# Two attention blocks on 1x1 convolutions: channels on the partitions from load to store, without layout transposes of x and x1

### Which function is being tuned?

```python
h = group_norm(x, gn_scale, gn_bias)              # 32 groups of 4 channels, over tokens and group
q = h @ wq + bq ; k = h @ wk + bk ; v = h @ wv + bv
attn = softmax(q @ k.T * 128 ** -0.5, axis=-1)    # 256 x 256 for each batch
x1 = (attn @ v) @ wo + bo + x
q, k, v = split_heads(x1 @ w_qkv + b_qkv)         # 8 heads of 16
q = softmax(q, axis=-1)                           # over the 16 channels of a head
k = softmax(k, axis=-2)                           # over the 256 tokens
context = einsum('nelk,neld->nekd', k, v)
out = einsum('nekd,nelk->neld', context, q)       # heads put together again
y = x1 + (out @ w_out + b_out) * sigmoid(gamma) + beta
```

### What does the change do?

The host hands x over as (channel, batch, token), the weights already transposed where that is wanted and packed into three tensors, the vectors as columns of one tensor, and turns the output (batch, channel, token) back. In the kernel, xT_all is loaded directly, the attention product has vals as its fixed operand and gives x1 with channels on the partitions, and so does the last product for y. The weight transposes and the transposes of x and x1 are gone; those of the probabilities, of k and of q stay. The division by the sum of the probabilities is done on the probabilities before their transposes (GpSimd for seven batches, VectorE for batch 0), the sum being taken by the exponential. The low part of x1 is made on GpSimd. Group statistics are gathered by one product of spread channel statistics, with eps added in by another. The fill matmuls are 9 where there were 28, the batches go in another order, and each batch has PSUM banks of its own choice instead of one bank per purpose.

```diff
+VECTORS = ["L0_conv_gn_scale", "L0_conv_gn_bias", "L0_conv_bq", "L0_conv_bv", "L0_conv_bo", "L1_conv_b_qkv",
+           "L1_conv_b_out", "L1_conv_gamma", "L1_conv_beta", "L0_conv_bk"]
...
+        STAT_SETS = [(0, 1), (1, 2), (2, 4), (4, 6), (6, 8)]
...
+                sp.dma_start(xT_all[:, a:z, :], xT[:, a:z, :]).then_inc(x_in[n], 16)
...
+            def normal_probs(b):
+                for j in range(J):
+                    p = pool.tensor_scalar(probs[:, b, j, :], probs[:, b, j, :], s_inv[:, b, j:j + 1], None, ALU.mult)
+                p.then_inc(pn_pool, 1)
+
+            def x1T_low(b):
+                pool.tensor_tensor(x1T_lo[:, b, :], x1T[:, b, :], x1T_hi[:, b, :].bitcast(F32),
+                                   ALU.subtract).then_inc(x1T_lo_ready, 1)
+
+            def x1_plus_bias(b):
+                pool.tensor_scalar(y_all[:, b, :], x1T[:, b, :], y_bias[:, :], None, ALU.add).then_inc(x1b_ready, 1)
...
-            def xT_copy(b):
-                after(act, stats_ready, b)
-                act.activation(xT_all[:, b, :], xT_ps(b), ACT.Copy).then_inc(xT_copied, 1)
...
             def s_exp(b):
                 for j in range(J):
+                    e = act.activation(probs[:, b, j, :], full(S_PS[b])[:, j, :], ACT.Exp, bias=neg_smax[:, b, j:j + 1],
+                                       accum_out=s_sum[:, b, j:j + 1])
...
+            def spread_stats(n):
+                a, z = STAT_SETS[n]
+                dve.tensor_tensor(spread[:, a:z, :, :], stats[:, a:z, :].unsqueeze(2).to_broadcast([P, z - a, GC, 6]),
+                                  place[:, :].unsqueeze(1).unsqueeze(3).to_broadcast([P, z - a, GC, 6]),
+                                  ALU.mult).then_inc(spread_ready, 1)
+
+            def group_stats(n):
+                a, z = STAT_SETS[n]
+                for b in range(a, z):
+                    first = (b - a) * GC * 6
+                    g = dve.bn_aggr(mv[:, b, :], banks[GATHER_PS[n]][:, first:first + GC * 6])
+                g.then_inc(mv_ready, 1)
...
+                dve.scalar_tensor_tensor(out=hT[:, b, :], in0=xT_all[:, b, :], scalar=mv[:, b, 0:1],
+                                         in1=gn_a[:, b:b + 1].to_broadcast([P, L]), op0=ALU.subtract,
+                                         op1=ALU.mult).then_inc(h_ready, 1)
...
+            def x1_sum(b):
+                dve.scalar_tensor_tensor(out=x1T[:, b, :], in0=wide(ATT_PS[b]), scalar=v_bias[:, :], in1=xT_all[:, b, :],
+                                         op0=ALU.add, op1=ALU.add).then_inc(x1T_ready, 1)
...
+            def gather(n):
+                a, z = STAT_SETS[n]
+                pe.matmul(banks[GATHER_PS[n]][:, 0:(z - a) * GC * 6], same_group[:, :],
+                          spread[:, a:z, :, :].rearrange("p b s k -> p (b s k)"), start=False, stop=True).then_inc(gather_done, 1)
...
             def att_product(b):
-                after(pe, val_ready, b)
-                after(pe, pT_ready, b)
-                for j in range(J):
-                    for k in range(J):
-                        m = pe.matmul(att_ps[:, j, :], probsT[:, b % RING, k, j * P:(j + 1) * P], vals[:, b, k, :],
-                                      start=(k == 0), stop=(k == J - 1))
+                for k in range(J):
+                    m = pe.matmul(wide(ATT_PS[b]), vals[:, b, k, :], probsT[:, b, k, :], start=(k == 0), stop=(k == J - 1))
                 m.then_inc(att_done, 1)
-
-            def x1_transposes(b):
-                after(pe, x1_ready, b)
-                for j in range(J):
-                    t = pe.transpose(x1T_ps[:, j * P:(j + 1) * P], x1[:, b, j * C:(j + 1) * C], ident[:, :])
-                t.then_inc(x1T_done, 1)
...
             def y_product(b):
-                after(pe, m_ready, b)
-                after(pe, qT_ready, b)
-                for j in range(J):
-                    m = pe.matmul(y_ps[:, j * C:(j + 1) * C], qT[:, b, j * P:(j + 1) * P], m_s[:, b, :],
-                                  start=True, stop=True)
-                m.then_inc(y_done, 1)
+                pe.matmul(wide(Y_PS[b]), m_s[:, b, :], qT[:, b, :], start=True, stop=True).then_inc(y_done, 1)
...
+        "in_x": ins["x"].reshape(B, H * W, C).transpose(2, 0, 1),
...
+    return np.ascontiguousarray(r.results[0]["out_y"].transpose(0, 2, 1).reshape(B, H, W, C))
```

More of the change, by code:

```diff
@@ L49, in build @@
[L49 to L54, removed]
+        same_group = sb("same_group", [P, P])
+        same_head = sb("same_head", [P, P])
+        place = sb("place", [P, GC])
+        neg_half = sb("neg_half", [P, J])
+        added_eps = sb("added_eps", [P, J, GC, J, 3])
@@ L59, in build @@
[L59 to L63, removed]
+        a_full = sb("a_full", [P, C])
         a_hi = sb("a_hi", [P, C], F32R)
         a_lo = sb("a_lo", [P, C], F32R)
-        fold = sb("fold", [P, 2])
-        a_bias = sb("a_bias", [P, 1])
@@ L68, in build @@
         wvo = sb("wvo", [P, C])
[L69 to L82, removed]
+        bq_scaled, a_bias, v_bias, sig_e, sig_d, sig, y_bias0, y_bias = (
+            sb(n, [P, 1]) for n in ("bq_scaled", "a_bias", "v_bias", "sig_e", "sig_d", "sig", "y_bias0", "y_bias"))
@@ L127, in build @@
[L127 to L138, removed]
@@ L196, in grouped, with wide, square, col @@
+        REST_PS = 7
+        def wide(n):
+            return banks[n][:, 0:L]
+        def square(n):
+            return banks[n][:, 0:C]
+        def col(n):
+            return banks[n][:, 0:1]
+        def pairs(n):
+            return banks[n][:, 0:J * C].rearrange("p (j c) -> p j c", j=J)
+        def full(n):
+            return banks[n][:, :].rearrange("p (j l) -> p j l", j=J)
+        def both(n):
+            return banks[n][:, :].rearrange("p (j a c) -> p j a c", j=J, a=2)
         def grouped(t):
@@ L238, in _, with squares @@
         def _(pool):
-            def square(t, side, first, signal):
+            def squares(t, side, first, signal):
                 v = t[:, :].rearrange("p (g s) -> p g s", s=side)
@@ new lines, in _ @@
+            normal_probs(6)
+            pool.wait_ge(x1T_hi_ready, 3)
+            x1T_low(4)
+            pool.wait_ge(qmax_ready, 2)
+            q_shift(0)
+            x1_plus_bias(4)
+            pool.wait_ge(x1T_ready, 4)
+            x1_plus_bias(3)
+            pool.wait_ge(s_inv_ready, 8)
+            normal_probs(7)
+            pool.wait_ge(x1T_hi_ready, 4)
+            x1T_low(3)
+            q_normal(1)
+            pool.wait_ge(x1T_hi_ready, 5)
+            x1T_low(2)
+            pool.wait_ge(qmax_ready, 3)
@@ new lines, in _ @@
+            pool.wait_ge(x1T_hi_ready, 8)
+            x1T_low(7)
+            pool.wait_ge(qmax_ready, 4)
+            q_shift(3)
+            x1_plus_bias(7)
+            pool.wait_ge(qmax_ready, 5)
+            q_shift(6)
+            pool.wait_ge(qinv_ready, 4)
+            q_normal(3)
+            pool.wait_ge(qmax_ready, 6)
+            q_shift(5)
+            pool.wait_ge(qmax_ready, 7)
+            q_shift(7)
+            pool.wait_ge(qinv_ready, 5)
+            q_normal(6)
+            pool.wait_ge(qinv_ready, 6)
@@ new lines, in _ @@
+            s_exp(1)
+            act.wait_ge(h_ready, 5)
+            h_high(4)
+            act.wait_ge(u_done, 3)
+            u_high(3)
+            act.wait_ge(smax_ready, 2)
+            s_exp(0)
+            h_high(5)
+            act.wait_ge(u_done, 4)
+            u_high(2)
+            act.wait_ge(u_done, 5)
+            u_high(4)
+            act.wait_ge(h_ready, 8)
+            h_high(6)
+            val_copy(4)
+            val_copy(5)
+            act.wait_ge(pT_done, 1)
+            pT_copy(1)
@@ new lines, in _ @@
+            val_copy(7)
+            act.wait_ge(smax_ready, 3)
+            s_exp(3)
+            act.wait_ge(u_done, 6)
+            u_high(5)
+            pT_copy(0)
+            act.wait_ge(smax_ready, 4)
+            s_exp(4)
+            act.wait_ge(smax_ready, 5)
+            s_exp(2)
+            act.wait_ge(val_done, 8)
+            val_copy(6)
+            act.wait_ge(x1T_ready, 1)
+            x1T_high(1)
+            h_high(7)
+            u_high(6)
+            act.wait_ge(pT_done, 4)
@@ new lines, in _ @@
+            act.wait_ge(qb_ready, 1)
+            v_copy(1)
+            act.wait_ge(x1T_ready, 3)
+            x1T_high(4)
+            act.wait_ge(qsh_ready, 1)
+            q_exp(1)
+            act.wait_ge(qb_ready, 2)
+            v_copy(0)
+            act.wait_ge(smax_ready, 8)
+            s_exp(7)
+            act.wait_ge(pT_done, 6)
+            pT_copy(6)
+            act.wait_ge(x1T_ready, 4)
+            x1T_high(3)
+            k_exp_t(0)
+            act.wait_ge(kmax_ready, 2)
+            k_exp_t(4)
@@ new lines, in _ @@
+            act.wait_ge(x1T_ready, 5)
+            x1T_high(2)
+            act.wait_ge(pT_done, 7)
+            pT_copy(5)
+            act.wait_ge(qsh_ready, 2)
+            q_exp(0)
+            act.wait_ge(pT_done, 8)
+            pT_copy(7)
```

(342 more changed lines are left out.)

1276 lines of the change are left out of this document (485 added, 791 removed).

### Where does the old version spend its time?

The page is one execution under the profiler, slowest core; times in us unless marked ns, Lnnn a source line. Parts: engine busy times, 40 slices in busy tenths (PEclk is TensorE's granted clock), DMA queues, the critical chain, the costliest instruction groups (busy, mean ns, idle before and its releaser), DMA issues.

```text
span 63.8 us, 1497 instructions
## 1 busy us (share of the span) xinstructions
PE 57.5 (90%) x473; PEld 55.9 (88%) x473; DVE 48.6 (76%) x161; ACT 43.5 (68%) x129; POOL 35.2 (55%) x65
## 2 busy tenths in 40 slices
PE   2999699997997999999999999999999999999630
PEld 2998599986996999999999999999999999998420
DVE  1007759989999987979889998598999699887220
ACT  0366059865978798894779899397579797686400
POOL 4880063658479569668492474980756334369000
PEclk9999999999999999999999999999999999999997
DMA  0865874700000000000000000020020100202222
GB/s 0 231 201 121 258 239 106 35 5 0 0 0 15 0 5 0 0 0 10 0 5 0 0 0 0 0 82 10 0 82 26 56 0 0 82 0 82 98 82 82
DMA packets 4568, 3.05 MB, mean 48 GB/s; under 512 B 1104, under 2 KB 4560, under 8 KB 4560
## 3 DMA queue, kind: packets, MB, share of 16 engines
q1 hardware_dynamic: 3984, 2.69, 15.6%
q10 hardware_dynamic: 576, 0.26, 1.5%
HBM read 1.90 MB, written 1.05 MB: 46 GB/s over the span
## 4 chain that ended last, share of the span: by engine, by line
PE 74%; DVE 16%; issue 4%; ACT 2%; ACTq 0%; DVEq 0%
PE bank L976 10%; PE bank L935 8%; PE bank L937 7%; PE bank L936 7%; PE bank L1030 6%; PE bank L874 6%; PE bank L1012 6%; DVE hT L661 5%; PE bank L967 5%; PE bank L952 3%; PE bank L1018 3%; PE bank L1005 3%; PE bank L983 3%; PE bank L1023 2%; PE bank L881 2%
## 5 line engine op out<-in xcount | busy, mean ns | idle before, releaser
L320 POOL TENSOR_TENSOR q<-q,q_inv 128x256 f32<-128x256 f32 x8 | 5.0, 622 | 6.5 <-DVE q_inv L720 6.3
L976 PE MATMUL bank<-vals,probsT 128*128 128x129 f32 x64 | 8.4, 274 | 0.0
L874 PE MATMUL bank<-rest 128*128 128x256 f32 (+1 forms) x28 | 7.1, 376 | 1.3 <-DVE rest L733 1.3
L976 PEld LDWEIGHTS bank<-vals,probsT 128*128 128x128 f32 x64 | 7.8, 191 | 0.0
L304 POOL TENSOR_TENSOR hT_lo<-hT,hT_hi 128x256 fp32r<-128x256 f32 x7 | 5.1, 734 | 4.8 <-ACT hT_hi L428 4.3
L315 POOL TENSOR_TENSOR q<-q,q_max 128x256 f32<-128x256 f32 x8 | 5.0, 621 | 4.8 <-DVE q_max L712 4.8
L439 ACT ACTIVATE probs<-bank,neg_smax 128x256 f32<-128x256 f32 x16 | 6.7, 479 | 0.2 <-DVE neg_smax L678 0.2
L874 PEld LDWEIGHTS bank<-rest 128*128 128x128 f32 x28 | 5.2, 254 | 1.3 <-DVE rest L733 1.3
L597 DVE BATCH_NORM_STATS2 stats<-bank 128x6 f32<-128x256 f32 x8 | 3.2, 423 | 4.0 <-PE bank L881 4.0
L326 POOL TENSOR_TENSOR y_all<-x,y_bias 128x256 f32<-128x256 f32 x8 | 5.8, 731 | 0.6 <-DVE y_bias L654 0.6
L952 PE MATMUL bank<-wvo,hT 128*128 128x128 f32 x32 | 5.1, 282 | 1.0 <-DVE hT L661 1.0
(11 more groups left out here) (129 smaller groups left out, 200.5 us busy)
## 6 DMA issues: line engine op xcount, KB each, us to landing
out_y<-y_all SPq DMA_DIRECT2D x8, 128.0 KB, 1.7
x_all<-in_x SPq DMA_DIRECT2D x3, 256.0 KB, 4.0
x_all<-in_x SPq DMA_DIRECT2D x2, 128.0 KB, 2.5
w<-in_L_conv_w_qkv SPq DMA_DIRECT2D x1, 192.0 KB, 4.3
wq_s<-in_L_conv_wq ACTq DMA_DIRECT2D x1, 64.0 KB, 2.6
wk_s<-in_L_conv_wk ACTq DMA_DIRECT2D x1, 64.0 KB, 2.7
wv_s<-in_L_conv_wv ACTq DMA_DIRECT2D x1, 64.0 KB, 3.6
wo_s<-in_L_conv_wo ACTq DMA_DIRECT2D x1, 64.0 KB, 3.7
```

The source lines that it names most:

```text
L320: pool.tensor_tensor(grouped(q[:, b, :]), grouped(q[:, b, :]), over_heads(q_inv[:, b, :]), ALU.mult).then_inc(q_ready, 1)
L874: pe.matmul(rest_ps[:, 0:width], rest[:, 0:P], rest[:, 0:width], start=True, stop=True)
L976: m = pe.matmul(att_ps[:, j, :], probsT[:, b % RING, k, j * P:(j + 1) * P], vals[:, b, k, :], start=(k == 0), stop=(k == J - 1))
```

### How long did it take before?

| | before |
|---|---|
| time, median of 2 runs | 65.41 us (65.16 to 65.67) |
| the profiled execution: its time, its span | 65.49 us, 63.8 us |
| mean granted TensorE clock | 0.993 of full speed |
| PE busy | 57.5 us (90%), 473 instructions |
| PE weight load busy | 55.9 us (88%) |
| VectorE busy | 48.6 us (76%), 161 instructions |
| ScalarE busy | 43.5 us (68%), 129 instructions |
| GpSimd busy | 35.2 us (55%), 65 instructions |
| chain that ended last | PE 74%, VectorE 16%, issue 4%, ScalarE 2% |

### What did the forecast say?

TensorE was taken to bound the kernel after the front: 3.5 us removed, less 0.5 not recovered, plus 1.5 for the front, less 1 for gaps, gave 3.5 to 4 us gained, 61.7 us, range 59.3 to 64.3.

### What happened to the run time?

The kernel now needs 8.1% more time.

The changed kernel takes 70.92 us (median of 11 executions, 70.45 to 73.02) against 65.56 us before (65.16 to 66.05): a ratio of 1.081, 95% interval 1.076 to 1.085. It is slower by 5.4 us, where 61.7 us and a gain were forecast. The profiled execution took 71.17 us with a span of 69.4 us.

What follows compares the result with a forecast made beforehand.

Steps and rivals of the forecast that it cites:

- TensorE sets the time, so count its work.: Past the front, TensorE, busy all of 30 to 50 us, bounds; removed transposes save 3.5 us over eight batches.
- GpSimd gains about 12 us (estimate at 0.4 to 0.7 us an operation): Probability divisions and x1T_lo on GpSimd add about 12 us; x plus bias leaves, 5.8 us: near 41 of some 60.
- About 1 us of new gaps on TensorE: In each batch's chain, the added GpSimd steps cost TensorE about 1 us of new gaps in all.
- The strongest rival named in the prediction: GpSimd becomes pacer between exp and transposes, TensorE's front at half clock: 4 to 5 us gaps, 66.0 us; no separate chance.
- The first hT about 2 us earlier, the rest of the front following by 1 to 1.5 us: In the front, lighter group statistics bring first hT, at 9.77 us, about 2 us earlier; the rest 1 to 1.5.

Runs made afterwards that it cites:

- GpSimd relieved: Changed kernel with GpSimd's divisions as TENSOR_TENSOR with the column broadcast and x1 plus y_bias on ScalarE, no added fill; 65.41 us, ratio to before 1.005.
- the two-input form on GpSimd: Changed kernel with GpSimd's 22 multiplications and additions by a column written as TENSOR_TENSOR, column broadcast; 66.27 us, ratio to before 1.016.
- GpSimd relieved and the fill at the start: Changed kernel, broadcast-column divisions, y_bias on ScalarE, 15 fill matmuls at the start instead of 9, 12 more between narrow products; 62.97, 67.68, 63.4, 67.31 us.

### Why was the prediction wrong?

**The main cause.** The change made GpSimd, which runs its queue in order, the engine that sets the time from 25 to 50 us. It was forecast at about 41 us of work and has 49.4 (35.2 before), and it is busy for 19.9 us of the 20 between 30 and 50, while TensorE falls from 20 to 14.9. With the same instructions written in a form that takes 0.64 us instead of 0.94 on GpSimd, and nothing else changed, the kernel took 66.3 instead of 70.9 us; with the divisions in that form and x1 plus y_bias moved to ScalarE, it took 65.4 us, equal to the kernel before within its interval (ratio 0.997 to 1.013). So of the 9.2 us between the forecast (61.7) and the measurement (70.9), GpSimd's load is 5.5 us, 4.65 of them by the form alone; the other 3.7 us show up in the front, as far as one profiled execution tells.

**TensorE sets the time, so count its work.** Right for the kernel before, and applied to the kernel after without asking again who would be first. The transposes of x and x1 did go, and their worth is visible only when GpSimd is out of the way: with GpSimd relieved and more fill matmuls ahead, one execution whose front ran at full rate took 62.97 us. Its first scores begin at 13.99 us, just where they began before, and its span is 2.6 us shorter (61.2 against 63.8).

**"GpSimd gains about 12 us (estimate at 0.4 to 0.7 us an operation)": this is the term that failed first.** It stood for 14 divisions and the eight low parts of x1. A multiplication of 256 columns by a column of scalars took 0.94 us, 14 of them 12.9 us; the low part of x1 took 5.8 us, at the 734 ns that the prediction itself named for it, which had left the divisions only some 6 of the 12 us, 0.44 us each; and x1 plus y_bias, whose form the change altered in the same way, rose from 0.73 to 0.93 us each. So 18.7 us came where 12 were put, and 1.6 us of form change that the prediction did not mention. The estimate had no row of this form behind it: the profile before held only two-operand GpSimd instructions of this size, at 0.62 to 0.74 us, so anything below 0.62 us took one operand fewer to be cheaper. The Trainium skill (GPSIMD Engine Reference, section 4.1, Engine selection) points the same way, that GpSimd is about twice as slow as VectorE with two inputs and roughly at line rate with one. The measurement goes the other way here: 0.93 us with one tensor and a column, 0.64 and 0.62 us with the column broadcast as a second tensor, for the same 128 by 256 elements.

**"About 1 us of new gaps on TensorE".** In the windows from 30 to 50 us alone it came to 5.1 us, and to 0.5 us when the shorter form had brought GpSimd to 43.0 us, near the forecast's 41; so with its load right this step would have held. 41 of 60 us would have looked harmless as an average, and 49 of 69 does too; but most of these instructions cannot begin before the first scores and must be done before the last projections, so the load is concentrated where TensorE's own work is. The strongest rival named in the prediction, GpSimd as the pacer with a front at half clock, is what happened. Its 4 to 5 us of gaps for both together were too mild: GpSimd's load alone cost 5.5 us.

**Would any engine have done?** The division ahead of the transposes is not the trouble in itself: on GpSimd in the shorter form it hardly delays TensorE (0.7 us of waits instead of 5.0). But moved to VectorE whole it returned only 2.9 us (68.0 us). In the one execution profiled it then stands ahead of hT for later batches, in a stretch of 7 us without a gap on VectorE, and TensorE waits 1.3 us for that hT; that this is all of the difference was not tested. And x1 plus y_bias, which nothing needs before the last sum of its batch, was worth 2.7 us when taken away from GpSimd alone (68.2 us). An operation off the path still costs its duration when its queue is the path.

**"The first hT about 2 us earlier, the rest of the front following by 1 to 1.5 us": the second term that failed.** The first half held: 8.07 us instead of 9.77. The second did not: the first scores came 2.0 us later, at 15.97 instead of 13.99 us. TensorE's passes of 256 columns came every 0.22 us up to 16.3 us, where the kernel before had them every 0.12 us from about 5 us on. Before, 13 fill matmuls in a row (3.1 us, four of them of 128 columns and nine of 256) and transposes of 128 columns preceded the full rate, and 15 more fill matmuls followed up to 12.8 us; now 9 of 256 columns (2.3 us), then products of 24 to 48 columns and a gap of 1.2 us. The prediction named the nine fill matmuls only in its rival. The Trainium skill (TensorE: Matmul & The Clock Gate, Part 1) says that the half rate is the default and that activity releases it; the spacing agrees, while the granted clock in the changed kernel's rows reads 1.00 throughout. The price of this second cause is some 2 us: with GpSimd relieved, 64.5 to 66.3 us without extra fill (65.4 in the median, 65.9 in the profiled execution, at half rate to 19 us), and 62.97 us in the profiled execution whose fill brought the front to full rate. That rests on one profiled execution; the same kernel took 67.3 and 67.7 us in others. So more fill is no safe cure: where it stayed at half rate it delayed the work behind it, with the first scores at 17.56 instead of 15.97 us in two traces of kernels with 14 more fill matmuls. In the changed kernel as it is, the same gain of the front nearly vanished behind GpSimd (70.26 us with the first scores 1.5 us earlier).

**What is left.** 62.97 us is 1.3 us over the forecast of 61.7, about what the prediction gave the front. In that execution too the first hT came early (8.12 us), and yet the first scores began no earlier than before (13.99 us), though TensorE ran at full rate. Between 12 and 20 us TensorE is busy for 6.1 of 8 us while VectorE is full, as it nearly was before (7.8 of 8 us): it paces this stretch, and an earlier first hT did not shorten it. Which of VectorE's work holds it was only read, not tested.

### What carries over to other kernels?

When a change moves work off the bound engine onto another, add up the receiving engine's work over the stretch in which it must be done, not over the whole span, and count the duration of the very form of the instruction from a row; without a row, an operand fewer is no reason to take it as cheaper. When a change makes one part of a front earlier, ask which engine paces the rest of it. An in-order queue that is full makes everything in it critical, so shortening or moving its least urgent entries is the first remedy to try. And where matmuls are removed from a front, look at the spacing of the passes as well as at the granted clock.

### What did the runs show of the hardware?

In these traces the form of a GpSimd instruction mattered more than its number of operands: TENSOR_SCALAR with a column took 920 to 1122 ns for 128 by 256 fp32 elements (median 922), TENSOR_TENSOR with that column broadcast 618 to 641 ns on average, TENSOR_TENSOR with two full operands 730 ns.

A VectorE instruction with two SBUF operands can be stretched by GpSimd's work, and the other way round. The same division of batch 0 on VectorE, in the changed kernel and in the one with the two-input form on GpSimd:

```profile
21.43 0.69 DVE L703 TENSOR_TENSOR probs<-probs,s_inv 128x512 f32<-128x512 f32 x1
```

```profile
21.40 1.22 DVE L703 TENSOR_TENSOR probs<-probs,s_inv 128x512 f32<-128x512 f32 x1
```

In the second GpSimd worked on two hT_lo between 21.33 and 23.21 us:

```profile
21.33 1.88 POOL L251 TENSOR_TENSOR hT_lo<-hT,hT_hi 128x256 fp32r<-128x256 f32 x2
```

Those two took 0.94 us each instead of 0.73, so both sides lost. With x1 plus y_bias on ScalarE as well, the division fell at 22.91 us, where GpSimd was idle from 23.00 to 23.67 us, and took 0.69 us. In the first trace, one-column divisions ran on GpSimd until 22.0 us and VectorE's instruction was not stretched. But the one-column form is not free of it: with all divisions on VectorE, an x1 plus y_bias on GpSimd that started together with one (30.63 and 30.64 us) took 1.45 instead of 0.93 us, and the division 0.71. Which side loses was not worked out.

The rate of TensorE in the front can differ for the same work. Two kernels with the same 14 more fill matmuls, which differ on GpSimd alone, issued the same TensorE instructions up to 10.9 us at the same times to 0.02 us. From there on the passes of one came every 0.12 us, those of the other every 0.21 us until 19 us:

```profile
14.69 0.29 PE L1031 MATMUL bank<-hT_lo,uT_hi 128*128 128x256 f32 x1
14.81 0.28 PE L1032 MATMUL bank<-hT_hi,uT_lo 128*128 128x256 f32 x1
```

```profile
17.92 0.41 PE L1031 MATMUL bank<-hT_lo,uT_hi 128*128 128x256 f32 x1
18.14 0.41 PE L1032 MATMUL bank<-hT_hi,uT_lo 128*128 128x256 f32 x1
```

That the spread of one and the same kernel (62.97 and 67.68 us with GpSimd relieved and the fill at the start) has this reason is likely, but only the first of these was profiled.
